# Local attention: the projections a step sooner, the transposes of q and k a step later, and the maximum between rotary and sums of squares

## Chip, cores and metric

One core of one Trainium2 chip. The metric is the device time of one execution in microseconds; before the change the median of three runs was 1717.89 us.

## The reference, cut to what matters

x has 32 batches of 128 tokens by 128 channels. Two blocks come first: a cross attention with an 8-expert feed-forward, and a second cross attention. Behind them stand two layers (DEPTH = 2) of local attention, each with a gated feed-forward. The change concerns the local attention:

```python
h = shift_token(x)                      # second half of the channels from the token before
q, k, v = split(h @ wqkv, 3)            # 8 heads of 64
q, k = l2norm(q) * qs, l2norm(k) * ksc
q, k = rotary_xpos(q, k)                # t * cos * scale + rotate_half(t) * sin * scale
sim = (q * 8) @ k.T                     # masked to a band: j <= i <= j + 64
attn = softmax(sim)
x = x + (attn @ v) @ wo                 # then shift, layer norm, gated feed-forward, and x + that
```

## The kernel before

The work is written by hand, engine by engine, as a software pipeline over the 32 batches. A step `i` runs one `body(it)` on each engine, and `it.b(lag)` is the batch `i - lag` at that step, or none outside 0 to 31. Engines execute in their written order and wait on counting semaphores (`wait_ge`, `count`). `d[...]` are tiles in SBUF, `R[0]` to `R[3]` are four PSUM slots of two banks. `pipeline` unrolls four steps per turn of the loop, and `it.m(lag, size)` picks the buffer. `it.seen(n)` and `past(b)` leave out waits that have nothing to wait for at the start.

The stages of one batch in the local attention and their lags before the change:

- lag 0: SyncE loads the shifted rows of Z into `d_zx` with two DMAs (L1697, L1698). In the first layer VectorE makes these rows of Z from X right before (L1602), in the second they are there.
- lag 1: TensorE transposes z (L1522); ScalarE copies it to `hT` high (L1574), VectorE subtracts for the low part (L1646, `d_hl`).
- lag 2: TensorE projects q, k (six matmuls) and v (three) by `passes` (L459 to L461); ScalarE squares q and k (L1549) and copies v (L1557); VectorE sums the squares (L1612), sets their floor (L1617) and makes the rotary products A (L1618) and B (L1620, two instructions); GpSimd takes the power (L1666), adds A and B (L1668) and scales k (L1671).
- lag 3: eight transposes of q and k (L1479), the copy qT (L1553), mask product and scores (L1503, L1506), the maximum (L1629) and its product `nm` (L1633), eight exponentials (L684).
- lag 4: transposes of the weights (L1488), their copy (L1562), weights times v (L1533).
- lag 5: reciprocal and `on` (L1592, L1594), its transposes (L1496) and copy (L1566), the output product (L1527), the addition to Z (L1651), and SyncE's store of shifted Z to H2 (L1703, L1704).
- lag 6: statistics of H2 (L1641, L912, L914) and their root on GpSimd (L919).

The order of a step on TensorE is: projections, transposes of q and k, of the weights, of `on`, mask and scores, transpose of z, output product, weights times v. On VectorE it is: `on`, Z, sums of squares, floor, A, B, maximum, `nm`, first statistics, `hl`, addition to Z, last statistics. `c_into_d`, `d_into_f` and `f_into_d` interleave the first and last steps of the local attention (`d`) with those of the attention before it (`c`) and of the feed-forward (`f`).

Of the kernel before, what the change touches and what calls it, by code (L numbers as in the profile page):

```python
# [7 lines left out]
F32 = mybir.dt.float32  # L8
# [8 lines left out]
NB = 32  # L17
# [95 lines left out]
def program(nc, out, x_in, ctx_in, mask_in, wq0_in, wkv0_in, wo0_in, nrm0_in, wg_in, w1e_in, w3e_in, w2e_in,  # L113
            l1_in, wqkv_in, qks_in, wol_in, lng_in, w1l_in, b1l_in, w2l_in,
            ident_in, band_in, rot_in, keyi_in, head_in):
    with ExitStack() as ctx:
# [192 lines left out]
        d["r"] = at("d_r", [128, 2, 16])  # L309
# [1108 lines left out]
        def qk_slot(it):  # L1418
            return R[2] if first_batch(it, 2) else R[0]

        def v_bank(it):
            return R[3][:, 1, :] if first_batch(it, 2) else R[1][:, 0, :]
# [21 lines left out]
        def da_tensor(e, l):  # L1444
            t, B = d, NB * l

            def body(it):
# [3 lines left out]
                b = it.b(2)  # L1451
                if b is not None:
                    x = [x[:, it.m(2, 2), :] for x in t["hT"]]
                    if first_batch(it, 3):
                        slot_free(e, l, 0)
                        slot_free(e, l, 1)
                    elif past(b - 1):
                        e.wait_ge(S("d_rot"), count(b - 1, 3, 3, base=B))
                        e.wait_ge(S("d_sq"), count(b - 1, base=B))
                    if it.seen(4):  # L1460
                        e.wait_ge(S("d_max"), nth(it.upto(4, B), 2, 2))
                    e.wait_ge(S("d_hl"), count(b, base=B))
                    for h in range(2):
                        mm = passes(e, qk_slot(it)[:, h, :], x, [w[:, 512 * h:512 * h + 512] for w in wqkv[l]])
                    mm.then_inc(S("d_qkp"), 1)
                    if first_batch(it, 2):
                        slot_free(e, l, 3)
                    if it.seen(2):
                        e.wait_ge(S("d_hl"), it.upto(2, B))
                    if it.seen(6):  # L1470
                        e.wait_ge(S("d_add"), it.upto(6, B))
                    passes(e, v_bank(it), x, [w[:, 1024:1536] for w in wqkv[l]]).then_inc(S("d_vp"), 1)
                b = it.b(3)
                if b is not None:
                    if it.seen(4):
                        e.wait_ge(S("d_exp"), it.upto(4, B))
                    e.wait_ge(S("d_key"), count(b, 3, 3, base=B))
                    for c in range(8):
                        mm = e.transpose(R[2][:, c // 4, 128 * (c % 4):128 * (c % 4) + 128],  # L1479
                                         t["A"][:, it.m(3, 2), 128 * c:128 * c + 128], ident[:])  # L1480
                    mm.then_inc(S("d_qkTp"), 1)
                b = it.b(4)
                if b is not None:
                    if it.seen(5):
                        e.wait_ge(S("d_div"), nth(it.upto(5, B), 2, 2))
                    e.wait_ge(S("d_exp"), count(b, base=B))
                    for c in range(8):
                        mm = e.transpose(R[3][:, c // 4, 128 * (c % 4):128 * (c % 4) + 128], t["p"][:, it.m(4, 2), c, :], ident[:])  # L1488
                    mm.then_inc(S("d_PT"), 1)
                b = it.b(5)  # L1490
                if b is not None:
                    if it.seen(6):
                        e.wait_ge(S("d_oTe"), it.upto(6, B))
                    e.wait_ge(S("d_div"), count(b, 2, 2, base=B))
                    for c in range(4):
                        mm = e.transpose(R[1][:, 1, 128 * c:128 * c + 128], t["on"][:, it.m(5, 2), 128 * c:128 * c + 128], ident[:])  # L1496
                    mm.then_inc(S("d_OT"), 1)
                b = it.b(3)
# [10 lines left out]
                if it.b(5) is not None or it.b(1) is not None:  # L1509
                    if it.seen(3):  # L1510
                        e.wait_ge(S("d_v"), it.upto(2, B))
                    if it.static:
                        if it.seen(3):
                            e.wait_ge(S("d_hl"), it.upto(2, B))
                        if it.seen(6):
                            e.wait_ge(S("d_add"), it.upto(6, B))
                b = it.b(1)
                if b is not None:
                    e.wait_ge(S(f"d_z_{it.m(1, 4)}"), 8 * (b + B) + 32 - 8 * it.m(1, 4))
                    if first_batch(it, 1, 1):  # L1520
                        slot_free(e, l, 2 + it.i - 1)
                    e.transpose(z_bank(it), t["z"][:, it.m(1, 4), :], ident[:]).then_inc(S("d_zT"), 1)  # L1522
                b = it.b(5)
                if b is not None:
                    e.wait_ge(S("d_oTe"), count(b, base=B))
                    for c in range(4):
                        mm = e.matmul(R[1][:, 0, 0:128], t["oT"][:, c, :], wol[:, l, c, :], start=(c == 0), stop=(c == 3))  # L1527
                    mm.then_inc(S("d_wo"), 1)
                b = it.b(4)
                if b is not None:  # L1530
                    e.wait_ge(S("d_pT"), count(b, base=B))
                    for h in range(HL):
                        mm = e.matmul(R[3][:, h // 4, 65 * (h % 4):65 * (h % 4) + 65], t["pT"][:, 4 * (h % 2) + h // 2, :],  # L1533
                                      t["v1"][:, it.m(4, 4), h, :], start=True, stop=True)
# [3 lines left out]
        def da_scalar(e, l):  # L1538
            t, B = d, NB * l

            def body(it):
                b = it.b(2)
# [460 lines left out]
```

## Time and profile before

| | |
|---|---|
| median of 3 runs | 1717.89 us (1716.89 to 1719.15) |
| profiled execution, its own time | 1718.51 us |
| span in the profile | 1716.7 us |
| TensorE matmul busy | 1499.0 us, 87% |
| VectorE busy | 1262.6 us, 74% |
| ScalarE busy | 1112.5 us, 65% |
| GpSimd busy | 893.2 us, 52% |
| mean granted TensorE clock | 0.961 of full |

Matmul ends are modelled, so a busy TensorE is not one at its peak. Steps of the local attention fill the span from about 945 to 1250 us and from about 1330 to 1640 us. An instruction that waits shows as idle time in square brackets behind it, with what ended it.

### The profile page before, as it was taken

What the parts mean: (1) busy time and instruction counts of PE and PEld (TensorE: products, weight loads), DVE (VectorE), ACT (ScalarE), POOL (GpSimd) and SP (SyncE); (2) the same over time, 40 slices, a digit from 0 to 9 for tenths busy, and PEclk for the clock granted to TensorE, in tenths of its full rate; (3) what the DMA queues carried; (4) which work ended last, traced back from release to release, by engine and by line L of the source; (5) the groups of instructions that cost most, each with busy time, mean ns of one, the idle gap of its engine ahead of it and who ended that gap; (6) DMA issues with size and microseconds to landing.
All of it is one profiled execution on the core that took longest, in us unless ns stands there. A gap on an engine that the chain in (4) does not pass through costs nothing.

```text
span 1716.7 us, 38875 instructions
## 1 busy us (share of the span) xinstructions
PE 1499.0 (87%) x12380; PEld 1238.4 (72%) x12443; DVE 1262.6 (74%) x3064; ACT 1112.5 (65%) x2628; POOL 893.2 (52%) x789
## 2 busy tenths in 40 slices
PE   4898888888859986888887799999889899999888
PEld 3777777677648865667666688888767688888766
DVE  6888888888745547777774788888755677877766
ACT  4887777777615546666665577777733677777632
POOL 4667777677540005444440677777600777777600
PEclk8999999999859997999998999999999999999999
DMA  9700000000012331000000000000000000000000
GB/s 383 282 1 11 10 9 10 10 16 10 14 36 80 86 98 40 15 15 14 15 16 5 10 16 13 15 14 13 11 11 2 5 17 14 13 15 13 11 18 37
DMA packets 75548, 61.24 MB, mean 36 GB/s; under 512 B 40257, under 2 KB 61121, under 8 KB 74689
## 3 DMA queue, kind: packets, MB, share of 16 engines
q1 hardware_dynamic: 71360, 51.69, 9.3%
q0 software_dynamic: 4096, 8.40, 1.7%
q8 instruction: 49, 0.80, 0.2%
q14 instruction: 43, 0.34, 0.1%
HBM read 21.30 MB, written 30.41 MB: 30 GB/s over the span
## 4 chain that ended last, share of the span: by engine, by line
PE 35%; DVE 33%; ACT 19%; issue 8%; POOL 3%; DMA 1%; DVEq 0%; SPq 0%; ACTq 0%; POOLq 0%
ACT d_p L684 10%; DVE slot L1629 5%; DVE d_ss L1612 5%; DVE d_B L1620 4%; DVE d_A L1618 4%; PE slot L459 4%; ACT d_sq L1549 4%; PE slot L1177 3%; PE slot L460 3%; PE slot L461 3%; PE slot L1748 3%; PE slot L546 2%; PE slot L1228 2%; ACT c_pT L1254 2%; PE slot L1048 2%
## 5 line engine op out<-in xcount | busy, mean ns | idle before, releaser
L1666 POOL TENSOR_TENSOR d_r<-d_vv,nhalf 128x16 f32<-128x16 f32 x64 | 186.2, 2909 | 209.6 <-DVE d_vv L1617 209.6
L919 POOL TENSOR_TENSOR rs<-mv,nhalf 128x1 f32 (+1 forms) x160 | 96.9, 605 | 301.4 <-DVE mv L914 221.2
L684 ACT ACTIVATE d_p<-slot,d_nm,d_r 128x128 f32<-128x128 f32 x512 | 185.9, 468 | 49.5 <-DVE d_nm L1633 49.5
L684 ACT ACTIVATE a_p<-slot,a_nm,a_rq 128x77 f32<-128x77 f32 x512 | 164.0, 429 | 35.4 <-DVE a_nm L708 35.4
L1668 POOL TENSOR_TENSOR d_A<-d_A,d_B 128x1024 f32<-128x1024 f32 x64 | 151.4, 2365 | 0.0
L1612 DVE TENSOR_REDUCE d_ss<-d_sq 128x16 f32<-128x1024 f32 x64 | 78.1, 1220 | 98.4 <-ACT d_sq L1549 98.4
L1533 PE MATMUL slot<-d_v,d_pT 128*128 128x65 f32 x1024 | 121.4, 272 | 0.0
L684 ACT ACTIVATE c_p<-slot,c_nm 128x77 f32<-128x77 f32 x512 | 117.5, 362 | 4.3 <-DVE c_nm L1287 4.3
L1533 PEld LDWEIGHTS slot<-d_v,d_pT 128*128 128x128 f32 x1024 | 119.6, 192 | 0.0
L1254 ACT ACTIVATE c_pT<-slot 77x1024 f32<-77x1024 f32 x64 | 65.5, 1023 | 78.3 <-PE slot L1177 78.3
L974 POOL TENSOR_TENSOR a_rq<-a_vvq,nhalf 128x16 f32<-128x16 f32 x32 | 93.4, 2920 | 0.0
L1629 DVE TENSOR_REDUCE slot<-slot 128x8 f32<-128x1024 f32 x64 | 78.9, 1233 | 12.3 <-PE slot L1506 9.2
L1549 ACT ACTIVATE d_sq<-slot 128x1024 f32<-128x1024 f32 x64 | 67.7, 1058 | 24.1 <-PE slot L461 24.0
L1387 POOL DMA_INDIRECT c_yg<-answers,c_gi x64 | 63.7, 995 | 36.7 <-POOL c_gi L1383 25.5
L1506 PEld LDWEIGHTS slot<-d_qT 64*128 64x128 f32 x1024 | 62.4, 188 | 27.5 <-issue 27.5
L1620 DVE TENSOR_TENSOR d_B<-slot,T 128x512 f32<-128x512 f32 x128 | 81.7, 679 | 0.0
L1776 ACT ACTIVATE f_gl<-slot,b1l 128x512 f32<-128x512 f32 (+1 forms) x48 | 32.9, 685 | 72.5 <-PE slot L461 71.1
L1177 PE MATMUL slot<-ident,c_p 128*77 128x128 f32 x512 | 72.5, 287 | 7.4 <-ACT c_pT L1254 7.4
L1553 ACT ACTIVATE d_qT<-slot 128x1024 f32<-128x1024 f32 x64 | 65.7, 1027 | 19.8 <-PE slot L1479 19.8
L1527 PE MATMUL slot<-wol,d_oT 128*128 128x128 f32 x512 | 74.0, 287 | 4.6 <-ACT d_oT L1566 4.6
L1618 DVE TENSOR_TENSOR d_A<-slot,T 128x1024 f32<-128x1024 f32 x64 | 77.9, 1217 | 0.0
L570 PE MATMUL slot<-a_kb,a_qT 128*128 128x154 f32 x512 | 77.4, 294 | 0.4 <-DVE a_pT L807 0.4
(282 smaller groups left out, 4558.1 us busy)
## 6 DMA issues: line engine op xcount, KB each, us to landing
routed<-zero SPq DMA_DIRECT2D x2, 9216.0 KB, 48.9
b_x<-routed SPq DMA_DIRECT2D x80, 64.0 KB
answers<-b_y SPq DMA_DIRECT2D x40, 128.0 KB
X<-in_x SPq DMA_DIRECT2D x2, 1024.0 KB, 7.3
d_zx<-Z SPq DMA_DIRECT2D x64, 32.0 KB
H<-Z SPq DMA_DIRECT2D x64, 32.0 KB
out<-f_o SPq DMA_DIRECT2D x8, 256.0 KB, 2.0
d_zx<-Z SPq DMA_DIRECT2D x64, 31.8 KB
```

Source lines behind the costliest of these rows:

```text
L684: i = e.activation(t["p"][:, h, :], R[slot][:, k // nbank, nk * (k % nbank):nk * (k % nbank) + nk], ACT.Exp, bias=t["nm"][:, h:h + 1], sca ...
L919: return e.tensor_tensor(rs[:, bass.ds(b, 1)], mv[:, bass.ds(b, 1), 1:2].rearrange("p a b -> p (a b)"), nhalf[:, 0:1], ALU.pow)
L1177: mm = e.transpose(R[1][0:SK, k // 4, 128 * (k % 4):128 * (k % 4) + 128], t["p"][:, it.m(5, 2), 8 * half + k, :], ident[:])
L1254: e.activation(t["pT"][0:SK, 8 * half:8 * half + 8, :].rearrange("p (a c) t -> p a (c t)", a=2), R[1][0:SK, :, :], ACT.Copy).then_inc(S((" ...
L1533: mm = e.matmul(R[3][:, h // 4, 65 * (h % 4):65 * (h % 4) + 65], t["pT"][:, 4 * (h % 2) + h // 2, :], t["v1"][:, it.m(4, 4), h, :], start= ...
L1549: e.activation(t["sq"][:].rearrange("p (a b) -> p a b", a=2), qk_slot(it)[:], ACT.Square).then_inc(S("d_sq"), 1)
L1612: e.tensor_reduce(t["ss"][:, p, :], t["sq"][:].rearrange("p (h d) -> p h d", d=DL), AX.X, ALU.add)\
L1618: e.tensor_tensor(A, qk, T1[:, l, :, :].unsqueeze(2).to_broadcast([128, 2, HL, DL]), ALU.mult)
L1620: i = e.tensor_tensor(Bt[:, :, :, 32 * h:32 * h + 32], qk[:, :, :, 32 - 32 * h:64 - 32 * h], T2[:, l, :, 32 * h:32 * h + 32].unsqueeze(2). ...
L1629: e.tensor_reduce(R[0][:, 0, 0:8], R[2][:].rearrange("p a (j k) -> p a j k", k=128), AX.X, ALU.max, negate=True)\
L1666: e.tensor_tensor(t["r"][:, p, :], t["vv"][:, p, :], nhalf[:, 0:16], ALU.pow).then_inc(S("d_key"), 1)
L1668: e.tensor_tensor(t["A"][:, p, :], t["A"][:, p, :], t["B"][:, p, :], ALU.add).then_inc(S("d_key"), 1)
```

## The change

In the local attention:

- The projections of q, k and v run at lag 1, in the same step as the transpose of z, and behind the scores and the transposes of `on`. The squares and the copy of v stand last on ScalarE.
- VectorE still makes rotary and sums at lag 2, now A and B first, then `hl`, maximum and `nm`, then sums of squares and floor, then Z, statistics and the addition to Z.
- Everything from the transposes of q and k on has a lag one greater (4 to 7 for 3 to 6), so that `d_r` has four buffers instead of two, and a layer has one more step with work in it.
- TensorE's order is: transposes of q and k, of the weights, of z, mask and scores, transposes of `on`, projections, output product, weights times v.
- GpSimd adds A and B before the power instead of after it.
- The small results move in PSUM: the maximum from `R[0]` to `R[1][:, 0]`, z and the output product from `R[1][:, 0]` to `R[1][:, 1]`, the bank of the transposes of `on`. The waits follow; new are those of A on `d_qkTp`, of the transposes of `on` on `d_hl`, of the projection of v on `d_v` and `d_max`, and of its copy on `d_PV`.
- At the edges the third step of `d` comes behind the last of `c`, and a step of the feed-forward moves one step of `d` on.

The diff cut to its core: TensorE (transposes of q and k, of the weights, of z, of `on`, then the projections), ScalarE, VectorE, GpSimd and the edges. Removed lines stand only where no moved block is meant.

```diff
-        d["r"] = at("d_r", [128, 2, 16])
+        d["r"] = at("d_r", [128, 4, 16])
...
-            if first_batch(it, 1, 1):
-                return R[2 + it.i - 1][:, 0, 128:256]
-            return R[1][:, 0, 128:256]
+            return R[2][:, 0, 128:256] if first_batch(it, 1) else R[1][:, 1, 128:256]
...
+                b = it.b(4)
+                if b is not None:
+                    if it.seen(5):
+                        e.wait_ge(S("d_exp"), it.upto(5, B))
                     e.wait_ge(S("d_key"), count(b, 3, 3, base=B))
...
+                b = it.b(5)
...
+                b = it.b(1)
+                if b is not None:
+                    if first_batch(it, 1):
+                        slot_free(e, l, 2)
+                    if first_batch(it, 2):
+                        slot_free(e, l, 1)
+                    if it.seen(7):
+                        e.wait_ge(S("d_add"), it.upto(7, B))
+                    e.wait_ge(S(f"d_z_{it.m(1, 4)}"), 8 * (b + B) + 32 - 8 * it.m(1, 4))
+                    e.transpose(z_bank(it), t["z"][:, it.m(1, 4), :], ident[:]).then_inc(S("d_zT"), 1)
+                b = it.b(4)
...
+                b = it.b(6)
+                if b is not None:
+                    if it.seen(7):
+                        e.wait_ge(S("d_add"), it.upto(7, B))
+                    if it.seen(1):
+                        e.wait_ge(S("d_hl"), it.upto(1, B))
+                    e.wait_ge(S("d_div"), count(b, 2, 2, base=B))
+                    for c in range(4):
+                        mm = e.transpose(R[1][:, 1, 128 * c:128 * c + 128], t["on"][:, it.m(6, 2), 128 * c:128 * c + 128], ident[:])
+                    mm.then_inc(S("d_OT"), 1)
...
+                    x = [x[:, it.m(1, 2), :] for x in t["hT"]]
+                    if first_batch(it, 2):
+                        slot_free(e, l, 0)
+                    elif past(b - 1):
+                        e.wait_ge(S("d_rot"), count(b - 1, 1, 3, base=B))
+                    e.wait_ge(S("d_hl"), count(b, base=B))
+                    for h in range(2):
+                        mm = passes(e, qk_slot(it, 1)[:, h, :], x, [w[:, 512 * h:512 * h + 512] for w in wqkv[l]])
+                    mm.then_inc(S("d_qkp"), 1)
+                    if first_batch(it, 1):
+                        slot_free(e, l, 3)
+                    elif not first_batch(it, 2):
+                        e.wait_ge(S("d_v"), count(b - 1, base=B))
+                    if it.seen(4):
+                        e.wait_ge(S("d_max"), nth(it.upto(4, B), 2, 2))
+                    passes(e, v_bank(it), x, [w[:, 1024:1536] for w in wqkv[l]]).then_inc(S("d_vp"), 1)
...
+                    e.activation(t["sq"][:].rearrange("p (a b) -> p a b", a=2), qk_slot(it, 1)[:], ACT.Square).then_inc(S("d_sq"), 1)
                     e.wait_ge(S("d_vp"), count(b, base=B))
+                    if past(b - 4):
...
+                b = it.b(2)
+                if b is not None:
+                    e.wait_ge(S("d_sq"), count(b, base=B))
+                    if past(it.i - 4):
+                        e.wait_ge(S("d_qkTp"), count(it.i - 4, base=B))
+                    qk = qk_slot(it, 2)[:].rearrange("p a (h d) -> p a h d", d=DL)
+                    A = t["A"][:, p, :].rearrange("p (a h d) -> p a h d", a=2, d=DL)
+                    Bt = t["B"][:, p, :].rearrange("p (a h d) -> p a h d", a=2, d=DL)
+                    e.tensor_tensor(A, qk, T1[:, l, :, :].unsqueeze(2).to_broadcast([128, 2, HL, DL]), ALU.mult)
...
+                    e.tensor_tensor(t["hT"][1][:, m, :], z_bank(it), t["hT"][0][:, m, :].bitcast(F32), ALU.subtract)\
+                        .then_inc(S("d_hl"), 1)
+                b = it.b(4)
+                if b is not None:
+                    e.wait_ge(S("d_S"), count(b, base=B))
+                    if it.seen(2):
+                        e.wait_ge(S("d_v"), it.upto(2, B))
+                    e.tensor_reduce(R[1][:, 0, 0:8], R[2][:].rearrange("p a (j k) -> p a j k", k=128), AX.X, ALU.max, negate=True)\
+                        .then_inc(S("d_max"), 1)
+
+                    e.wait_ge(S("d_max"), count(b, 1, 2, base=B))
+                    e.tensor_tensor(t["nm"][:].rearrange("p (a j) -> p a j", a=2), R[1][:, 0, 0:8].rearrange("p (a j) -> p a j", a=2),
+                                    t["r"][:, it.m(4, 4), 0:8].rearrange("p (j a) -> p a j", a=2), ALU.mult).then_inc(S("d_max"), 1)
+                b = it.b(2)
+                if b is not None:
+                    e.tensor_reduce(t["ss"][:, p, :], t["sq"][:].rearrange("p (h d) -> p h d", d=DL), AX.X, ALU.add)\
+                        .then_inc(S("d_rot"), 1)
+                    e.wait_ge(S("d_rot"), count(b, 2, 3, base=B))
+                    if past(it.i - 4):
+                        e.wait_ge(S("d_key"), count(it.i - 4, 2, 3, base=B))
+                    e.tensor_scalar(t["vv"][:, p, :], t["ss"][:, p, :], 1e-24, None, ALU.max).then_inc(S("d_rot"), 1)
...
-                    e.wait_ge(S("d_rot"), count(b, 2, 3, base=B))
-                    if past(it.i - 4):
-                        e.wait_ge(S("d_exp"), count(it.i - 4, base=B))
-                    e.tensor_tensor(t["r"][:, p, :], t["vv"][:, p, :], nhalf[:, 0:16], ALU.pow).then_inc(S("d_key"), 1)
+                    e.wait_ge(S("d_rot"), count(b, 1, 3, base=B))
+                    e.tensor_tensor(t["A"][:, p, :], t["A"][:, p, :], t["B"][:, p, :], ALU.add).then_inc(S("d_key"), 1)
                     e.wait_ge(S("d_rot"), count(b, 3, 3, base=B))
-                    e.tensor_tensor(t["A"][:, p, :], t["A"][:, p, :], t["B"][:, p, :], ALU.add).then_inc(S("d_key"), 1)
+                    if past(b - 4):
+                        e.wait_ge(S("d_exp"), count(b - 4, base=B))
+                    e.tensor_tensor(t["r"][:, it.m(2, 4), :], t["vv"][:, p, :], nhalf[:, 0:16], ALU.pow).then_inc(S("d_key"), 1)
...
             step(NB, 4, d, 0)
             step(NB, 4, d, 1)
             step(NB, 4, c, NB + 4)
-            step(NB, 4, d, 2)
             step(NB, 4, c, NB + 5)
             step(NB, 4, c, NB + 6)
+            step(NB, 4, d, 2)
...
+            step(NB, 4, d, NB + 4)
             if split:
                 step(NG, 2, f, 1, [0], 1)
-                step(NB, 4, d, NB + 4)
+                step(NB, 4, d, NB + 5)
                 step(NG, 2, f, 1, [1, 2], 1)
             else:
-                step(NB, 4, d, NB + 4)
+                step(NB, 4, d, NB + 5)
                 step(NG, 2, f, 1)
-            step(NB, 4, d, NB + 5)
             step(NB, 4, d, NB + 6)
```

## Rows read from the trace of the kernel before

**Rows 1.** Busy time in stretches: us, PE, PEld, DVE, ACT, POOL busy (instructions), clock, DMA.

```profile
1150.00:1200.00 50.00, 49.52 (x393) 41.98 (x397) 41.52 (x80) 37.13 (x74) 37.45 (x22) 1.00 0.06 14
...
1450.00:1500.00 50.00, 49.66 (x393) 42.06 (x398) 39.82 (x76) 37.90 (x74) 36.44 (x21) 1.00 0.06 14
```

**Rows 2.** Timeline of one step, first layer: start us, us, engine, line, operation.

```profile
1184.67 1.09 PE L1479 MATMUL slot<-ident,d_A 128*128 128x128 f32 x8
...
1185.64 1.22 DVE L1612 TENSOR_REDUCE d_ss<-d_sq 128x16 f32<-128x1024 f32 x1 [1.23 <-ACT d_sq L1549]
...
1186.88 0.13 PEld L1503 LDWEIGHTS slot<-bandb,identb 128*128 128x128 bf16 x2
1187.00 0.17 DVE L1617 TENSOR_SCALAR d_vv<-d_ss 128x16 f32<-128x16 f32 x1
1187.08 1.22 DVE L1618 TENSOR_TENSOR d_A<-slot,T 128x1024 f32<-128x1024 f32 x1
...
1187.33 2.91 POOL L1666 TENSOR_TENSOR d_r<-d_vv,nhalf 128x16 f32<-128x16 f32 x1 [2.49 <-DVE d_vv L1617]
...
1187.43 1.16 PE L1506 MATMUL slot<-d_qT 64*128 64x128 f32 x16
...
1188.21 1.28 DVE L1620 TENSOR_TENSOR d_B<-slot,T 128x512 f32<-128x512 f32 x2
...
1188.77 1.16 PE L1527 MATMUL slot<-wol,d_oT 128*128 128x128 f32 x8
1189.53 1.23 DVE L1629 TENSOR_REDUCE slot<-slot 128x8 f32<-128x1024 f32 x1
...
1189.76 1.90 PE L1533 MATMUL slot<-d_v,d_pT 128*128 128x65 f32 x16
...
1190.20 2.36 POOL L1668 TENSOR_TENSOR d_A<-d_A,d_B 128x1024 f32<-128x1024 f32 x1
1190.79 0.17 DVE L1633 TENSOR_TENSOR d_nm<-slot,d_r 128x8 f32<-128x8 f32 x1
...
1191.32 0.27 DVE L1646 TENSOR_TENSOR d_hTl<-slot,d_hTh 128x128 fp32r<-128x128 f32 x1
...
1191.71 0.19 PEld L459 LDWEIGHTS slot<-wqkv0h,d_hTl 128*128 128x128 f32 x1 [0.19 <-issue]
1191.74 0.47 PE L459 MATMUL slot<-wqkv0h,d_hTl 128*128 128x512 f32 x1
...
1192.02 0.56 DVE L914 TENSOR_TENSOR mv<-agg,eps 128x2 f32 x1
...
1193.34 0.43 DVE L1602 TENSOR_SCALAR Z<-X,mv,rs  x1
...
1193.75 1.06 ACT L1549 ACTIVATE d_sq<-slot 128x1024 f32<-128x1024 f32 x1
1193.95 0.86 PEld L1479 LDWEIGHTS slot<-ident,d_A 128*128 128x128 f32 x8 [0.32 <-ACT d_p L684]
...
1194.76 0.65 SPq L1698 DMA_DIRECT2D d_zx<-Z  x1
```

**Rows 3.** Timeline where the first layer begins: first load of z, its reader, first `nm`.

```profile
928.09 0.77 SPq L1698 DMA_DIRECT2D d_zx<-Z  x1
...
932.18 0.45 PE L1522 MATMUL slot<-ident,d_zx 128*128 128x128 f32 x1 [7.58 <-DMA d_zx<-Z]
...
959.84 0.17 DVE L1633 TENSOR_TENSOR d_nm<-slot,d_r 128x8 f32<-128x8 f32 x1
```

**Rows 4.** Timeline where the first layer ends: second store to H2 and the reader that waits.

```profile
1251.80 0.67 SPq L1704 DMA_DIRECT2D H<-Z  x1
...
1255.36 0.29 DVE L1641 BATCH_NORM_STATS2 st<-H 128x6 f32<-128x128 f32 x1 [2.29 <-DMA H<-Z]
```

**Rows 5.** Timeline in the first cross attention: a power on GpSimd beside a VectorE product.

```profile
79.09 2.92 POOL L974 TENSOR_TENSOR a_rq<-a_vvq,nhalf 128x16 f32<-128x16 f32 x1
81.00 0.80 DVE L691 TENSOR_TENSOR a_p<-a_p,a_rc 128x616 f32<-128x616 f32 x1
```

More of the change, by code:

```diff
@@ L1450, in body @@
                     e.wait_ge(S("d_con"), 7)
-                b = it.b(2)
+                b = it.b(4)
                 if b is not None:
[L1453 to L1476, printed above, removed]
+                    if it.seen(5):
+                        e.wait_ge(S("d_exp"), it.upto(5, B))
                     e.wait_ge(S("d_key"), count(b, 3, 3, base=B))
@@ L1479, in body @@
                         mm = e.transpose(R[2][:, c // 4, 128 * (c % 4):128 * (c % 4) + 128],
-                                         t["A"][:, it.m(3, 2), 128 * c:128 * c + 128], ident[:])
+                                         t["A"][:, it.m(4, 2), 128 * c:128 * c + 128], ident[:])
                     mm.then_inc(S("d_qkTp"), 1)
[L1482 to L1489, printed above, removed]
                 b = it.b(5)
@@ L1492, in body @@
                     if it.seen(6):
[L1493 to L1498, printed above, removed]
+                        e.wait_ge(S("d_div"), nth(it.upto(6, B), 2, 2))
+                    e.wait_ge(S("d_exp"), count(b, base=B))
+                    for c in range(8):
+                        mm = e.transpose(R[3][:, c // 4, 128 * (c % 4):128 * (c % 4) + 128], t["p"][:, it.m(5, 2), c, :], ident[:])
+                    mm.then_inc(S("d_PT"), 1)
+                b = it.b(1)
[9 more added lines that the diff above has]
+                b = it.b(4)
                 if b is not None:
@@ L1685, in body @@
             def body(it):
-                if it.static and l > 0 and it.i in (0, 4, 5):
-                    e.wait_ge(S("f_add"), count((0, 1, NG - 1)[(0, 4, 5).index(it.i)]))
+                if it.static and l > 0 and it.i in (0, 4, 6):
+                    e.wait_ge(S("f_add"), count((0, 1, NG - 1)[(0, 4, 6).index(it.i)]))
                 b = it.b(0)
@@ L1725, in body @@
                         else:
+                            e.wait_ge(S("d_v"), count(last))
                             e.wait_ge(S("d_oTe"), count(last))
@@ L1741, in body @@
                         if first_batch(it, 2):
-                            e.wait_ge(S("d_max"), count(last, 2, 2))
                             e.wait_ge(S("f_con"), l + 1)
@@ L1756, in body @@
                         if first_batch(it, 0):
[L1757 removed]
+                            e.wait_ge(S("d_rot"), count(last, 1, 3))
                             e.wait_ge(S("d_sq"), count(last))
```

149 lines of the change are left out of this document (51 added, 98 removed).

## Prediction

> **What bounds the kernel now.** I read the busy times by stretches first, then one step of the local attention instruction by instruction, then the places where the loads and the first step are to be seen. In both local attentions TensorE is busy for 49.5 to 49.7 of 50 us at the full granted clock (2.4 GHz), in the first (around 1150) as in the second (around 1450) [rows 1]. So it looks like a TensorE bound, but the busy time is modelled, and the reader should check it against a chain that closes. One step shows one: VectorE has waited 1.23 us for ScalarE's squares when it starts the sums of squares. Followed through the step [rows 2]: sums of squares 1185.64, floor 1187.00, rotary A 1187.08, B 1188.21, maximum 1189.53, `nm` 1190.79, eight exponentials and then the squares at 1193.75, whose next reader starts 1.17 later. That is 1.36 + 0.08 + 1.13 + 1.32 + 1.26 + 2.96 + 1.17 = 9.28 us. The mean over 25 steps is (1190.79 - 959.84) / 25 = 9.24 us [rows 2, 3]. The squares stand between the exponentials and the rotary, so the loop passes through two engines and leaves TensorE a little slack.
>
> **What the change removes.** The work stays the same, instruction for instruction; only order and lag change, and one step per layer is added to the pipeline. The squares of a batch are now read a step later, and the maximum comes before the sums, so the 9.28 us chain is gone. What is left of the exponential loop, counted from the start of the transposes of q and k: 2.21 to the first weights of the mask product, 0.55 to the scores, 1.16 of scores, 0.04, 1.26 to `nm`, 2.96 of exponentials: 8.2 us. That no longer bounds.
>
> **TensorE by itself in the new order.** Behind the two groups of transposes stands only the small transpose of z, so the mask product waits for the copy of qT at 2.21, where before the transposes of `on` filled that time. Then 0.55, scores 1.09 to the next group, `on` 0.49 (four transposes at the 0.11 of the eight in A's row and the start of a stalled group), nine projection matmuls 2.1 (1191.74 to 1193.95 less the wait for the exponentials), output product 0.9 (1188.77 to 1189.76 less its wait), and weights times v 1.75 [rows 2]. Sum 9.05 us, 0.19 under now.
>
> **The chain that can stand above it.** A may start only when A's slot has been transposed (the new wait on `d_qkTp`), at 1.13. A to B 1.13, B to the next 1.32, residual `hl` 0.27, hand-over to TensorE 0.12 (1191.59 to 1191.71): 3.97 instead of the 3.85 at which the transposes of `on` could start. They must wait for `hl`, as both use the same bank. With 0.49, 2.1, 0.9 and 1.75 behind it the step is 9.2 us [rows 2]. Lower end 9.05, upper 9.3 (another dispatch of a wait or two at about 0.1 each). I take 9.19, a gain of 0.05.
>
> **What the move does to the load of z.** This decides my forecast. In the first layer, row block b of Z is made on VectorE at step b (L1602), goes through SyncE's two DMAs into `d_zx`, and is transposed at step b + 1. Before, it is made early in the step (right behind `on`) and read late, between the scores and the output product of the next step, more than 10 us on. After, it is made behind maximum, `nm`, sums and floor, and read ahead of the mask product and scores, on which the next maximum hangs. So there is a new loop. From the start of the transpose of z: 0.69 to the scores (0.11, then 0.55 and a few hundredths), 1.16 of scores, 0.04, 1.26 to `nm`, 0.09 to the sums (no wait between them), 1.31 to the floor (1.36 in the row; a bit less with its own wait alone), 0.3 to Z (an estimate; floor to A takes 0.08, but Z's addresses are worked out first, and `on` to Z took 0.61), 1.42 from Z's start to the second DMA issue (1193.34 to 1194.76), landing, and 0.05 to TensorE [rows 2]. Without landing 6.3 us.
>
> The landing is not shown in the steady step, as nobody waits for it there. Bounds from the two waits that exist: the same-shaped store to H2, issued at 1251.80, releases its reader at 1255.36, 3.56 us; the first load of z, issued at 928.09, releases the transpose at 932.18, 4.09 us, as the first of several [rows 3, 4]. I take 3.7, nearer the store, whose queue is as quiet. The loop is then 6.3 + 3.7 = 10.0 us, 0.76 more than now; with 3.56 and the shortest dispatch 9.65, with 4.09 and the longest 10.4. In the other clock: Z would be issued at 8.3 and land at 12.0, wanted at 9.2 + 2.1 = 11.3, so the new loop binds unless the landing is under about 2.9 us.
>
> The Trainium skill (SBUF — State Buffer, The DMA setup-cost knee) gives a transfer a roughly fixed 2 us. By that the loop would be 8.3 us and z in time; by the rows it is 10.0. No row supports 2 us for this pair, so I keep the rows and count the rule as the first rival.
>
> In the second layer Z exists already; SyncE issues the load behind the store to H2 of the step before, about a step ahead of the need, so it is hidden there; uncovered it would cost the same 0.8 us per step. The waits added on ScalarE for `d_PV` and on TensorE for `d_v` and `d_max` name events more than a microsecond past: nothing, and at most a dispatch of 0.1 if one stands bare. SyncE issues the same four DMAs per batch; the store to H2 comes one step later and still lands before its statistics. GpSimd is busy 37.45 of 50 us [rows 1], 6.9 us per step, and stays so, with a whole step of slack for the keys.
>
> **Ends of the stage.** Each layer gets a step more. In the second, the chain A, B, projections, squares (about 5.5 us) fills two steps before the first scores; I put the first `nm` 5 us later. In the first layer those fill steps carry the z loop too (0.95 for transpose, copy and residual, then sums to landing: 7.7 us each), and the projections of batch 0 stand ahead of the tail of the attention before: 9 us later (5 to 11; now `nm` of batch 0 is at 959.84, 27.7 us behind the first transpose of z [rows 3]). At the other end the steps without projections are short (8.3 instead of 9.24), 1.5 us back per layer.
>
> **Sum.** First layer 28 steps x 0.76 = +21.3, second 28 x -0.05 = -1.4, fill +9 and +5, drain -3: +31 us. The profiled execution took 1718.5 us, so 1749; the median of the runs lies 0.6 lower: 1748.
>
> **Rivals.** A change of 0.2% (3.4 us) is about what a measurement here can tell.
> (1) The load of z lands in time (under 2.9 us). Both layers go at 9.19: 56 x -0.05 = -2.8, fill +5 +5, drain -3: about 1722. Against: 3.56 and 4.09 [rows 3, 4]. Range 1716 to 1726. It is where the figure of the Trainium skill would put it.
> (2) Faster: z in time and A early enough, so that `hl` ends before TensorE has finished the scores. It decides from 0.12 us less on the chain A, B, `hl`. 56 x -0.19 = -10.6 and fill of 2 us: 1709. For: TensorE's sum, and 49.5 of 50 busy; against: A's new wait.
> (3) Much slower: Z's subtraction and the statistics are blocked by GpSimd's power (2.91 us), which starts 0.16 after the floor's end (1187.33). The statistics' addition took 0.56 and ended with GpSimd's addition of 1190.20 to 1192.56 [rows 2], so such blocking exists. It would put 2.6 us on the z loop, 73 us, and about 1 us on each step of the second layer, 28: near 1850. The Trainium skill (SBUF — State Buffer, Who interferes with whom) says that VectorE with two SBUF inputs, or in a 2-port mode, and a GpSimd instruction that reads SBUF block one another for the whole instruction. Against: a VectorE product with two SBUF inputs took 0.80 us wholly inside a power of the same shape, 2.92 us [rows 5].
> (4) The z loop binds but is shorter, with TensorE's clock unharmed and a fill of 5: 1730 to 1737, the low side of my case.
>
> **Chances.** z loop as forecast 0.74, rival 1 0.08 (over half of it within 0.2%), rival 2 0.06, rival 3 0.04, rival 4 0.06, anything else 0.02. The main case by itself is 1734 to 1760: 28 x (9.65 to 10.4 less 9.24) is 11 to 32, the ends +-4, the second layer +-3. The range that leaves out no more than 2 in 10 is 1730 to 1762. Faster 0.07, same 0.06, slower 0.87.
>
> **What would show it.** Right: in the first local attention a step of 10.0 us, TensorE idle 0.7 to 1.2 us before each transpose of z with the DMA of `d_zx` as releaser, busy under 47 of 50 us; in the second 9.1 to 9.3 and no such wait; ScalarE's squares no longer waited for. Wrong: no DMA wait at z; a step in the second layer as long as in the first (then the cause is on the engines, not the load); Z or the statistics lasting over 1 us.

## The result and the profile after

The median went from 1718.52 us (before, run beside it on the same chip; 1716.89 to 1727.70) to 1744.44 us (1743.52 to 1745.62, four runs), a ratio of 1.0136 with a 95% interval of 1.0115 to 1.0158. The profiled execution took 1743.91 us, its span is 1742.1.

Busy times by stretches answer to [rows 1]: matmul, weights, VectorE, ScalarE and GpSimd busy, granted clock, DMA.

```profile
1150.00:1200.00 50.00, 45.69 (x361) 38.82 (x363) 38.10 (x76) 36.50 (x71) 34.66 (x22) 1.00 0.06 13
...
1450.00:1500.00 50.00, 48.80 (x400) 42.52 (x406) 39.58 (x77) 39.62 (x75) 37.90 (x24) 1.00 0.07 15
```

The two layers, alike before, are no longer alike. In the first TensorE lost 3.8 us of 50 at an unchanged clock. In the second 400 matmuls ran in place of 393: it is the faster one now. The page's chain of work that ended last names the newcomer:

```profile
PE 52%; DVE 22%; issue 8%; DMA 7%; ACT 6%; POOL 3%; SPq 1%; DVEq 0%; POOLq 0%; ACTq 0%
```

DMA held 1% of that chain before. One step of the first layer, in order of time (start, duration, engine, line, operation, idle time before it and its releaser), answers to [rows 2]:

```profile
1122.55 0.33 PE L1475 MATMUL slot<-ident,d_zx 128*128 128x128 f32 x1 [0.58 <-DMA d_zx<-Z]
...
1123.24 1.16 PE L1484 MATMUL slot<-d_qT 64*128 64x128 f32 x16
1124.45 1.23 DVE L1610 TENSOR_REDUCE slot<-slot 128x8 f32<-128x1024 f32 x1 [0.93 <-PE slot L1484]
1125.72 0.17 DVE L1614 TENSOR_TENSOR d_nm<-slot,d_r 128x8 f32<-128x8 f32 x1
1125.80 1.21 DVE L1618 TENSOR_REDUCE d_ss<-d_sq 128x16 f32<-128x1024 f32 x1
...
1127.15 0.17 DVE L1623 TENSOR_SCALAR d_vv<-d_ss 128x16 f32<-128x16 f32 x1
1127.44 0.35 DVE L1630 TENSOR_SCALAR Z<-X,mv,rs  x1
...
1128.80 0.67 SPq L1688 DMA_DIRECT2D d_zx<-Z  x1
1132.56 0.14 PEld L1475 LDWEIGHTS slot<-ident,d_zx 128*128 128x128 f32 x1 [1.00 <-DMA d_zx<-Z]
```

Read from one transpose of z to the next it closes: 0.69 to the scores, 1.21 to the maximum, 1.27 to `nm`, 0.08 to the sums of squares, 1.35 to the floor, 0.29 to Z, 1.36 to the second issue, 3.76 until TensorE goes on: 10.01 us. The waits of 1000 to 1240 us (total, times, longest), and then those of 1400 to 1600:

```profile
DVE slot L1610 <- PE slot L1484: 22.0, 24, 0.9
...
PEld slot L1475 <- DMA d_zx<-Z: 21.4, 24, 1.0
```

```profile
DVE d_rc L1581 <- PE slot L1525: 23.4, 22, 1.4
...
DVE slot L1610 <- PE slot L1484: 4.8, 23, 0.3
```

In the second layer no engine waits for the load, and the maximum waits 0.2 us a step for the scores in place of 0.9.

The product `nm` comes 64 times and makes a clock for the whole stage:

```profile
967.63 0.17 DVE L1614 TENSOR_TENSOR d_nm<-slot,d_r 128x8 f32<-128x8 f32 x1
...
1244.76 0.17 DVE L1614 TENSOR_TENSOR d_nm<-slot,d_r 128x8 f32<-128x8 f32 x1
...
1274.84 0.17 DVE L1614 TENSOR_TENSOR d_nm<-slot,d_r 128x8 f32<-128x8 f32 x1
...
1375.42 0.17 DVE L1614 TENSOR_TENSOR d_nm<-slot,d_r 128x8 f32<-128x8 f32 x1
...
1627.32 0.17 DVE L1614 TENSOR_TENSOR d_nm<-slot,d_r 128x8 f32<-128x8 f32 x1
...
1657.63 0.17 DVE L1614 TENSOR_TENSOR d_nm<-slot,d_r 128x8 f32<-128x8 f32 x1
```

These are batches 0, 28 and 31 of each layer. In the same way for every kernel, in us, from its one profiled execution ("step" is the mean of 28; "to layer 2" runs from batch 31 to the next layer's batch 0; "end" from the last `nm` to the end of the span):

| kernel | first `nm` | step, layer 1 | last 3 | to layer 2 | step, layer 2 | last 3 | end |
|---|---|---|---|---|---|---|---|
| before | 959.8 | 9.24 | 32.2 | 92.9 | 9.25 | 30.6 | 83.6 |
| after | 967.6 | 9.90 | 30.1 | 100.6 | 9.00 | 30.3 | 84.5 |
| e1, Z behind `nm` | 969.5 | 9.00 | 28.7 | 100.4 | 8.99 | 30.3 | 84.5 |
| e2, before, Z late | 957.7 | 10.26 | 33.9 | 92.9 | 9.24 | 30.6 | 83.7 |
| e3, one load | 967.9 | 8.99 | 30.1 | 100.5 | 9.00 | 30.3 | 84.5 |
| e4, memset | 966.8 | 10.04 | 29.3 | 100.5 | 9.00 | 30.8 | 84.3 |
| e5, starts | 960.7 | 9.00 | 28.7 | 98.0 | 9.00 | 28.7 | 84.6 |
| e6, starts and ends | 958.0 | 9.00 | 27.7 | 98.5 | 9.04 | 27.7 | 83.8 |
| e7, before, Z last | 958.8 | 9.24 | 32.1 | 92.9 | 9.25 | 30.6 | 83.6 |
| e8, sums twice | 966.4 | 11.35 | 30.3 | 99.5 | 9.07 | 31.8 | 84.2 |
| e9, before, all moved | 950.4 | 9.24 | 29.8 | 101.6 | 9.25 | 28.5 | 92.0 |
| e10, `hl` first | 968.1 | 9.04 | 29.9 | 98.2 | 9.00 | 30.3 | 84.3 |
| e11, before, start moved | 950.4 | 9.23 | 30.2 | 97.6 | 9.24 | 32.1 | 83.6 |
| e12, as e6 | 955.0 | 8.99 | 27.7 | 98.3 | 8.99 | 29.3 | 83.8 |

After less before: +7.8, 28 x 0.66 = +18.5, -2.1, +7.7, 28 x -0.25 = -7.1, -0.3, +0.9; together 25.4, the difference of the spans.

The first column also holds what comes ahead of the local attention. Its first Z, which stands ahead of every edit here, started anywhere from 923.2 to 931.1 us (927.0 in before, 927.2 in after, 929.2 in e1). Counted from there, the first `nm` comes after 32.8 us in before, 40.4 in after, 40.4 in e1, 40.2 in e10, 29.6 in e5, 31.3 in e6, 29.6 in e12, 25.3 in e9 and 27.2 in e11. e6 and e12 are the same kernel, so 1.7 us there are no effect of an edit; nor are the 1.6 between their last three steps of layer 2 (27.7 and 29.3, at a mean granted clock of 1.00 and of 0.86 in the last).

### The profile page after: what moved, and what is told of

It reads as the page before. It is cut to its first block, busy times and chain, and to the rows that moved or that the text cites. A ratio compares the mean times of both kernels' runs of the same rounds, so it can differ in the third digit from the quotient of the medians.

```text
span 1742.1 us, 38893 instructions
## 1 busy us (share of the span) xinstructions
PE 1494.5 (86%) x12380; PEld 1236.7 (71%) x12443; DVE 1256.2 (72%) x3064; ACT 1122.9 (64%) x2628; POOL 895.2 (51%) x789
## 4 chain that ended last, share of the span: by engine, by line
PE 52%; DVE 22%; issue 8%; DMA 7%; ACT 6%; POOL 3%; SPq 1%; DVEq 0%; POOLq 0%; ACTq 0%
DMA d_zx<-Z 7%; PE slot L459 5%; PE slot L1484 4%; PE slot L461 4%; PE slot L460 4%; PE slot L1177 3%; PE slot L1525 3%; PE slot L546 3%; PE slot L1738 2%; PE slot L1228 2%; DVE slot L1610 2%; DVE d_ss L1618 2%; PE slot L1464 2%; ACT c_pT L1254 2%; PE slot L1048 2%
## 5 line engine op out<-in xcount | busy, mean ns | idle before, releaser
L1464 PE MATMUL slot<-ident,d_p 128*128 128x128 f32 x512 | 70.6, 281 | 14.7 <-DVE d_on L1583 6.7
L1549 ACT ACTIVATE d_oT<-slot 128x512 f32<-128x512 f32 x64 | 38.3, 598 | 69.7 <-PE slot L1495 69.7
## 6 DMA issues: line engine op xcount, KB each, us to landing
d_zx<-Z SPq DMA_DIRECT2D x64, 31.8 KB
```

## Experiments on the z loop

**e1: Z behind `nm`** (after, one block moved)

```diff
+                (Z of batch b(0), L1630)
                 b = it.b(2)
                 ... ss (L1618), vv (L1623)
-                (Z of batch b(0), L1630)
```

> The changed kernel with one block moved on VectorE: Z of the batch to be loaded (L1630) is computed right behind the product nm (L1614) instead of behind the floor vv (L1623), which is about 1.35 us sooner in each step of the first layer. Theory (z loop): the first layer's steps are held by the loop z transposed, scores, maximum, nm, Z, two issues, landing 3.76; without the 1.35 it has 8.65, below the 9.04 of TensorE's own work, so the wait of the z transpose for its load is gone, the steps go from 9.92 to 9.0 to 9.1, and the whole from 1744 to some 1718 to 1724. The second layer doesn't change (it computes no Z). Rival (the changed order of the maximum and the sums is itself what costs, or GpSimd's power holds VectorE's work): nothing changes by over 3 us. Rival (the load is slow by itself in this stage): the wait stays, with over 4 us from the issue to its landing.

Measured: 1718.58 us, ratio to before 0.9994 (0.9976 to 1.0013). The step fell from 9.90 to 9.00, and the transpose of z waits for nothing, with 4.03 us from the second issue to it:

```profile
1123.98 0.65 SPq L1688 DMA_DIRECT2D d_zx<-Z  x1
...
1128.01 0.27 PE L1475 MATMUL slot<-ident,d_zx 128*128 128x128 f32 x1
```

The second layer did not move. So the whole loss in the first layer's steps was this one position in VectorE's order. The engines' other work is the same in both kernels. Z itself takes 0.53 to 0.61 us here, not 0.35: it starts some 0.5 us before the end of GpSimd's addition of A and B and ends 0.09 behind it. The room in the loop covers that.

**e3: one load for z** (after; the token shift of z is left out)

```diff
-                    e.dma_start(d["z"][:, m:m + 1, 0:64], Z[:, bass.ds(b, 1), 0:64])...
-                    e.dma_start(d["z"][1:128, m:m + 1, 64:128], Z[0:127, bass.ds(b, 1), 64:128])...
+                    e.dma_start(d["z"][:, m:m + 1, :], Z[:, bass.ds(b, 1), :])...
```

> The changed kernel with z fetched by one transfer of 128x128 instead of two (the second brought half of the columns one token lower: this kernel leaves that token shift of the local layers out). The theory of the z loop has the second issue in the loop, 0.68 us behind the first: the first layer's step shrinks from 9.92 to about 9.25, the whole by 18 to 20 us, to about 1725. If the single transfer lands later than either of the two did (twice the bytes), less. The second layer's steps stay at 9.04. Rival (loads don't set the step): under 3 us of change.

Measured: 1713.46 us, 0.9958 (0.9942 to 0.9973); step 8.99, not 9.25. The expectation took only the second issue's 0.68 out of the loop. The landing shrank too:

```profile
1122.77 0.52 SPq L1687 DMA_DIRECT2D d_zx<-Z  x1
...
1126.25 0.27 PE L1475 MATMUL slot<-ident,d_zx 128*128 128x128 f32 x1
```

TensorE begins 3.48 us after the issue and has not waited. Where a reader did wait, the DMA issues of this kernel (KB each, median us to landing) have

```profile
d_zx<-Z SPq DMA_DIRECT2D x64, 64.0 KB, 1.9
```

So the direction holds and the size was wrong: one transfer with rows of 512 bytes lands much sooner than a pair with rows of 256, one of them to the next partition. At the first layer's start, where a reader waits in both kernels, the two waits end 2.04 and 1.85 us after the issue in e3, 3.87 and 3.72 after the second issue in after.

**e4 and e8: more work ahead of Z** (after; a memset of 128x512 behind the floor, and the sums of squares computed once more ahead of themselves, both into a tile that nobody reads)

```diff
+                    e.memset(d["pad"][:], 0.0)                                        # e4, behind vv
+                    e.tensor_reduce(d["pad"][:], t["sq"]..., AX.X, ALU.add)           # e8, ahead of ss
```

> The changed kernel with one more instruction on VectorE, a memset of a 128x512 tile that nobody reads, behind the floor vv and so ahead of Z, in the steps of both layers. It should take 0.2 to 0.7 us. Theory (z loop): the first layer's steps grow by just its duration (slope 1; 28 steps, so 28 times it, +6 to +20 us), and the second layer's steps, which TensorE's work of 9.04 bounds with VectorE busy for some 7 of them, stay. Rival (VectorE as a whole bounds both layers): both layers grow alike. Rival (neither): no growth.

> The changed kernel with one more instruction on VectorE ahead of the sums of squares, in the steps of both layers: the same sums once more, into a tile that nobody reads; a row of such a sum is 1.21 us long. Theory (z loop, slope 1): Z and so the load start 1.2 us later in each step, the first layer's steps go from 9.90 to 11.1, the whole grows by 28 times 1.2, some 32 to 36 us (with the ends of the layer), to 1776 to 1782; in the second layer, where VectorE had some 1.9 us of room in 9.0, the steps grow by under 0.3. Rival (VectorE's total work bounds both layers): both grow alike by 0.5 to 1.2 a step.

Measured for e4: 1746.69 us, 1.0157 (1.0119 to 1.0195). The memset took 0.48, as expected, but the step grew by only 0.14:

```profile
1158.62 0.17 DVE L1624 TENSOR_SCALAR d_vv<-d_ss 128x16 f32<-128x16 f32 x1
1158.85 0.48 DVE L1625 MEMSET d_pad<- 128x512 f32 x1
...
1159.25 0.17 DVE L1632 TENSOR_SCALAR Z<-X,mv,rs  x1
...
1160.35 0.65 SPq L1690 DMA_DIRECT2D d_zx<-Z  x1
```

Z starts 0.34 later behind the floor than in after (0.63 for 0.29) and lasts 0.17 in place of 0.35, so it ends 0.16 later, and the second issue comes 0.08 later (1.73 behind the floor in place of 1.65). The memset hid part of Z's own start. "28 times its duration" was wrong: a dose is what it adds to the chain, 0.1 to 0.2 here, and the 0.14 a step is of that size; whether the slope is 1 this run is too small to tell. The second layer did not grow.

Measured for e8: 1789.42 us, 1.0416 (1.0386 to 1.0445), more than the 1776 to 1782 expected. Past the first four, 16 of the 24 steps took 10.9 to 11.1 us, 1.1 more than the same steps of after, and the second sum put 1.12 (from its start to the next, 1169.04 to 1170.16) on the chain; the other 8 took 12.2 to 12.6. Those 8 are just the steps with a mean granted clock of 0.86; each of the 16 has 1.00. In one stretch of five steps it was 0.93, in after 1.00:

```profile
1150.00:1200.00 50.00, 40.65 (x297) 33.76 (x296) 36.95 (x68) 29.88 (x57) 29.95 (x20) 0.93 0.06 12
```

So the slope is 1 on this larger dose in the steps at the full clock, and a second cost came with it, 1.1 to 1.6 us in each of the 8: TensorE, idle for longer in each step, ran part of the time at the lower clock level (1.2 GHz). The second layer grew by 0.07 a step. VectorE's total work bounds neither layer.

**e2 and e7: a late Z in the order of before** (before; Z moved from behind `on` to behind `nm`, and to the very end of the step)

> The kernel before with one block moved: Z of the batch to be loaded is computed near the end of VectorE's step, just ahead of the statistics of the sums, instead of right behind the product on. Theory (z loop): in the kernel before the transpose of z comes behind the scores and a whole set of transposes later, and is read in the next step, so some microseconds of room are there: the time stays within 4 us of 1718. Rival (a late Z costs in any order of the tensor engine): the steps of the first layer grow by up to 0.9 us, the whole by up to 25.

> The kernel before with Z computed as the very last thing of VectorE's step, even later than in the run that had it behind nm and lost 30 us. Theory (there Z fell under GpSimd's add, 2.35 us long: it took 1.45 us instead of 0.43, and hl, on which the projections wait, came that much later): at the end of the step GpSimd is in its product or idle, Z takes 0.35, hl is not held, the steps of the first layer stay at 9.2 to 9.3 and the whole at 1715 to 1725, although z is loaded later still. Rival (a late load of z costs in the order before too): at least as slow as that run, 1747 to 1758, with a wait for the load of z in the trace.

e2 surprised me: 1753.55 us, 1.0204 (1.0168 to 1.0239), with steps 1.02 longer: slower even than the rival said (0.9 a step, 25 in all). But no engine waited for the load of z. The rows show another cause:

```profile
1152.09 2.35 POOL L1668 TENSOR_TENSOR d_A<-d_A,d_B 128x1024 f32<-128x1024 f32 x1
...
1153.07 1.45 DVE L1633 TENSOR_SCALAR Z<-X,mv,rs  x1
...
1154.65 0.27 DVE L1646 TENSOR_TENSOR d_hTl<-slot,d_hTh 128x128 fp32r<-128x128 f32 x1
...
1154.97 0.50 PE L459 MATMUL slot<-wqkv0h,d_hTl 128*128 128x512 f32 x1 [1.05 <-DVE d_hTl L1646]
```

Z lasted 1.45 us and ended 0.08 after GpSimd's addition of A and B (1154.44). The low part `hl` came behind it, and TensorE stood 1.05 us before the projections. e7 put Z later still, at the end of the step: 1717.30 us, 1.0011 (0.9992 to 1.0031), steps of 9.24, with Z started only 0.07 before the end of the addition and as short as alone:

```profile
1152.22 2.36 POOL L1668 TENSOR_TENSOR d_A<-d_A,d_B 128x1024 f32<-128x1024 f32 x1
...
1154.51 0.34 DVE L1652 TENSOR_SCALAR Z<-X,mv,rs  x1
```

The projections are not behind it, and the second issue comes 3.13 us behind `nm`, in e2 2.74. So lateness of the load costs nothing in the old order, and e2 lost its time to Z being held until the addition ended, with `hl` queued behind. The Trainium skill (SBUF — State Buffer, Who interferes with whom) says that a VectorE instruction in a 2-port mode and a GpSimd instruction block each other on a shared pair of ports; e2's 1.45 for 0.34, ending with the addition, agrees, though no row shows in which mode Z runs. In after this does not happen at Z (0.35 in the steady steps), since Z stands next to the power.

## Experiments on the ends

In after, the first layer begins with TensorE idle for the first load, while the tail of the attention before it, ready, is queued behind the projections:

```profile
932.21 0.45 PE L1475 MATMUL slot<-ident,d_zx 128*128 128x128 f32 x1 [7.40 <-DMA d_zx<-Z]
...
933.35 0.79 PE L459 MATMUL slot<-wqkv0h,d_hTl 128*128 128x512 f32 x1 [0.69 <-DVE d_hTl L1603]
...
937.36 1.27 PE L1177 MATMUL slot<-ident,c_p 128*77 128x128 f32 x8
```

The second begins with projections that wait for `hl`, which VectorE computes behind A and B, and that then take 0.63 apiece in place of 0.39, at a granted clock of 0.50 (1358 to 1366):

```profile
1358.65 0.77 PE L459 MATMUL slot<-wqkv1h,d_hTl 128*128 128x512 f32 x1 [3.29 <-DVE d_hTl L1603]
```

**e10: `hl` first; e5: the starts rearranged; e6 and e12: the ends too** (all on e1)

```diff
+                early = it.static and it.i < 4          # e10, e5, e6: hl ahead of on, A and B
+                if early:
+                    low(it)
...
-            step(NB, 4, d, 1)                            # e5, e6
             step(NB, 4, c, NB + 4)
+            step(NB, 4, d, 1)
...                                                       # e5, e6: Z of batches 0 to 3 in step 0
-            step(NG, 2, f, 0)                            # e6
             step(NB, 4, d, NB + 2)
+            step(NG, 2, f, 0)
```

> The kernel with Z behind nm, with one edit besides: in the four first steps of each layer VectorE computes hl ahead of A and B. Theory (TensorE's waits of 2.4 to 3.3 us for hl in those steps lengthen the fill): from nm(31) of the first layer to nm(0) of the second 98.0 instead of 100.4, some 2 us less at the start of the first layer, the last steps as they were, so 3 to 6 us less than 1717 in all, and the rest of the gain of the version with the whole start rearranged, some 8 us, belongs to the order of the steps at the first layer's start. Rival (the gain in the second layer's start came from the order of the steps, which was changed only in the first layer): 100.4 stays.

> The kernel with Z behind nm, and the start of both layers rearranged: the step NB+4 of the stage before the first layer goes ahead of the layer's step 1 (TensorE stood still for 7.4 us there, waiting for the first load of z, with that stage's transposes ready behind it); Z of the batches 0 to 3 are computed together in step 0, so that their loads start at once; and in the four first steps of each layer VectorE computes the low part hl ahead of A and B, not behind them (TensorE waited 3.3 and 2.4 us for it in the second layer, and then ran the projections at half clock). Theory (the fill costs by these three waits): nm(0) of the first layer 8 to 13 us earlier, that of the second 3 to 5 us after its predecessor stage, steady steps 9.0 as in the kernel with Z behind nm; the whole 1700 to 1707. Rival (the fill is bound by the chain through GpSimd's add, power and product, 6.3 us a batch): under 4 us of gain. Rival (longer waits only move: the projections come when the clock is at half, and nothing is gained in the second layer).

> As the kernel with the rearranged start, and besides at the end of each layer the dense stage's first step goes behind the layer's step NB+2 instead of ahead of it: there its four normalised copies, 1.11 us each group, kept VectorE from rc and on, and TensorE stood still 2.3 us for the transposes of p. Theory: the three last steps of each layer go from some 9.6 to 10 us to 8.3 to 9, so 2 to 4 us less per layer, and the whole 4 to 8 us less than the kernel with the rearranged start. Rival (the work only moves into the next step, which then ends later): no change within 2 us.

e10: 1717.56 us, 0.9969 (0.9953 to 0.9985). That is 0.25% under the ratio of e1, some 4 us, as expected, but the two intervals overlap. From layer to layer 98.2, as expected, but nothing at the first start (40.2 us from the first Z for 40.4), and the step behind the first `nm` took 9.72 for 8.58. The wait of 3.29 is 0.96 now; the next batch's projections then wait longer:

```profile
1339.53 0.79 PE L459 MATMUL slot<-wqkv1h,d_hTl 128*128 128x512 f32 x1 [5.36 <-DVE d_B L1606]
```

They need the slot from which B is still read. Of waits of 3.3 and 2.4 us, 2.2 remained as a gain, and not all of it need be waiting: the mean granted clock from layer to layer rose from 0.92 to 0.97. The rival of e5, that waits only move, is half right.

e5: 1702.54 us, 0.9916 (0.9888 to 0.9944): first `nm` 10.7 earlier than in e1 counted from the first Z (8.8 by the table), as expected; 98.0 between the layers, 2.4 less where 3 to 5 were expected. e6: 1702.02 us, 0.9900 (0.9869 to 0.9931). The last three steps fell from 28.7 to 27.7 in both layers, less than the 2 to 4 us expected per layer, and the medians of e5 and e6 are 0.5 us apart where 4 to 8 were expected. That is what the rival said, no change within 2 us. e12, the same kernel once more: 1698.74 us, 0.9884 (0.9860 to 0.9908), 1.1% under before.

**e9 and e11: the same moves on the kernel before** (e9: the order of the starting steps, Z of batches 0 to 3 in step 0, and the dense stage's first step moved; e11 without the last)

> The kernel before with the rearrangements that are open to it too: the step NB+4 of the stage before ahead of the layer's step 1, Z of the batches 0 to 3 in step 0, and the dense stage's first step behind the layer's step NB+2. It asks how much of the gain of the last version is the change itself. Theory (the ends and the steady steps are separate accounts): the start of the first layer and the two ends give 4 to 9 us, the steps stay at 9.24, so 1708 to 1713, and the rearranged version of the changed kernel (1702) stays 6 to 11 us ahead. Rival (all the gain was in the ends): this kernel comes to 1703 or less.

> The kernel before with only the first layer's start rearranged (the step NB+4 of the stage before ahead of the layer's step 1, Z of the batches 0 to 3 in step 0). In the run that also moved the dense stage's first step, the start gave 9.6 us and the last steps 2 each, but from nm(31) on each layer's end lost 8.7, at a granted clock of 0.54. Theory (separate accounts): without that move only the 9.6 remain, 1708 to 1712, and the changed kernel with its rearrangements stays 5 to 9 us ahead. Rival (the 8.7 came from the start's edit): this kernel stays near 1717.

> The version with Z behind nm, the start of both layers and the end rearranged, once more and beside the kernel before with its own start rearranged: 1699 to 1705 again, 0.990 of the kernel before, and 0.4 to 0.6 per cent under that other kernel (56 steps of 9.00 in place of 9.24 are 13.3 us, of which the longer fill of two layers takes back about half). Rival (the change itself is worth nothing once both are rearranged): the two within 3 us.

e9: 1721.84 us, 0.9993 (0.9977 to 1.0008): outside what I expected. The start gave 7.5 counted from the first Z (9.4 by the table) and the last steps 2.4 and 2.1, but 8.7 and 8.4 were lost behind each layer's last `nm`. There TensorE ran at a low clock:

```profile
1248.00:1258.00 10.00, 8.87 (x34) 7.83 (x35) 1.73 (x6) 0.93 (x3) 0.55 (x1) 0.54 0.04 8
```

e11: 1711.95 us, 0.9960 (0.9944 to 0.9976). It keeps a gain at the start (5.6 counted from the first Z, 9.4 by the table), yet loses 4.7 between the layers with code that is there as in before. Behind the last `nm` of its first layer it too has a low clock; before, in the same 12 us, has the full one:

```profile
1239.00:1251.00 12.00, 9.43 (x52) 8.85 (x51) 2.96 (x13) 4.41 (x10) 1.11 (x2) 0.66 0.05 12
```

```profile
1251.00:1263.00 12.00, 8.22 (x64) 7.39 (x64) 3.44 (x13) 5.82 (x12) 1.11 (x2) 1.00 0.06 12
```

Before has its low stretch a step sooner: its last step in front of that `nm` (1236.94 to 1250.59) takes 13.65 us at a mean granted clock of 0.75, and the same step of e11 (1227.31 to 1238.96) 11.65 at 1.00, with the same code and the same TensorE wait in it (2.56 and 2.55, for `f_xn`). So e11 wins 2.0 there and loses 4.7 behind it, 2.7 net. Likewise 2.0 of the 2.4 that e9 won in these steps, and 4.7 of the 8.7 that it lost behind them, needn't come from the moved step; how much of the rest does is open. e12 ran beside e11 and is 13.2 us (0.8%) under it, more than the 5 to 9 expected. By the table, 28 x (9.23 - 8.99) + 28 x (9.24 - 8.99) = 13.7 comes from the steps, the later first `nm` takes 4.6 back, the last steps give 5.3 and what follows them takes 0.9. Counted from the first Z the later `nm` takes 2.4 back, not 4.6. So with the starts rearranged in both, the changed order itself is worth some 8 to 11 us in these two profiled executions; how much of the 5.3 it would keep without the moved end wasn't run, and part of it is the clock (e11's last step of the second layer took 13.60 us at 0.75).

## Why the prediction was right

**The z loop** (predicted 10.0, +21.3 us; measured 9.90 a step, +18.5) is shown: e1 removes it by moving one instruction, e3 by a shorter load, e8 lengthens it by what it adds; the dose of e4 was too small to tell. Its terms came out at 0.69, 1.21, 1.27, 0.08, 1.35, 0.29, 1.36 and 3.76 for 0.69, 1.20, 1.26, 0.09, 1.31, 0.3, 1.42 and 3.75. That one step is 10.01 us; the 24 steps past the first four run from 9.81 to 10.03 with a mean of 9.92, and three of the first four take 9.4, which makes 9.90.

**The landing** of 3.7 from the two waits of [rows 3, 4] was the deciding choice, and 3.76 was measured (3.72 to 3.78 in the 28 waits of the first layer). The Trainium skill's 2 us (SBUF — State Buffer, The DMA setup-cost knee), rival 1, fits e3's single load, 1.9, and not this pair. The Trainium skill (DMA: Bandwidth & Descriptors, Specifications) adds that transfers under 512 bytes are done by read-modify-write. No run here shows that: number of transfers, size of row and change of partition were changed together, so which of them costs the 1.9 us is open.

**The second layer** (predicted 9.19 and -1.4; measured 9.00 and -7.1) is the mis-sized term; it also lies outside the 9.1 to 9.3 that I had named as the sign of being right. I let the chain A, B, `hl` set the transposes of `on` at 3.97 us from the start of the step. Measured, that chain ends before TensorE is through with the scores:

```profile
1459.49 1.04 PE L1455 MATMUL slot<-ident,d_A 128*128 128x128 f32 x8
...
1462.24 1.16 PE L1484 MATMUL slot<-d_qT 64*128 64x128 f32 x16
1462.98 0.28 DVE L1603 TENSOR_TENSOR d_hTl<-slot,d_hTh 128x128 fp32r<-128x128 f32 x1
...
1463.34 0.66 PE L1495 MATMUL slot<-ident,d_on 128*128 128x128 f32 x4
```

`hl` ends at 3.77, the transposes start at 3.85, which is TensorE's own time: 1.10 behind the scores, as in the first layer (1123.24 to 1124.34), where `hl` had ended 0.82 us before. From B to what follows it is 1.19, not the 1.32 that I had taken from a row in which the follower, the maximum, has a semaphore wait of its own. So TensorE, with its one wait for the copy of qT, bounds the step: that part of rival 2 came true. My sum for it was 9.05, though its terms as listed add up to 9.09; measured, 2.75, 1.10, 0.41, 2.16, 0.89 and 1.73 make 9.04. I also left out that the transposes of p wait 0.4 us a step for `on`; it is hidden, as the mask product behind them needs the copy of qT, which ends at 1461.60, 0.05 before the weights of that product.

**The ends** (predicted +9, +5, -3) measured +7.8 (+7.6 from the first Z), +7.7, -2.4. That the last comes so near is partly luck: before's 32.2 for its last three steps holds a stretch at the lower clock, as does after's 30.1 (its 12.72 us step at 0.87). Where both orders ran these steps at the full clock, e11 took 30.2 and e1 28.7, which is the 1.5 per layer that I had forecast. The second start was under-sized: I had not seen that `hl` stands behind A and B there, nor that the clock would drop; with `hl` first (e10) 2.2 of it went. Sum predicted 31, measured 25.4. The errors of -2.8 (z loop), -5.7 (second layer), -1.2 (first start) and +2.7 (second start) partly cancel and leave the -5.6.

**Rival 3** (GpSimd's power blocks Z and the statistics) is out: Z took 0.35 in the steady steps and `mv` (L914), with two SBUF inputs, 0.16 inside the power, 54 times. The blocking that rival 3 describes holds here beside the addition (`mv` 0.47 to 1.83 in before) and not beside the power. **Rival 4** (a shorter loop, 1730 to 1737) is out with the loop at 9.9 to 10.

## What to carry to other kernels

When a reader moves earlier in a step, follow the loop through its producer as well: queue order, each issue and the landing. Take the landing from a wait of the same shape. If such a loop binds, the cheapest cure may be the producer's place, here one instruction moved by two places for some 25 us; but look at what GpSimd does at the new place. And keep steady steps and ends as separate accounts: here the steps gained 14 us and the deeper pipeline's starts took it back until their order was mended too.

## Not expected of the hardware

- Two transfers of rows of 256 bytes within SBUF, one to the next partition, landed 3.72 to 3.87 us after the second issue (after); one transfer of 512-byte rows, as many bytes as both, in 1.9 (e3, few waits).
- A VectorE instruction with two operands per partition (Z) that starts under GpSimd's addition of two 128x1024 tiles ends with it: 1.45 us in place of 0.34 (e2), 0.6 in the steps of e1 and 2.41 at its first layer's start. The maximum (1.23) and the sums of squares (1.21) took as long under that addition as elsewhere, and beside GpSimd's power, which lasts 2.9 us, Z took its 0.35.
- With a memset of 0.48 us ahead of it Z itself took 0.17 in place of 0.35 (e4).
- Code that is the same in before and e11 took 92.9 and 97.6 us, at a granted clock of 1.00 and of 0.66 in its first 12 us, and the step in front of it 13.65 and 11.65, at 0.75 and 1.00. The two kernels differ only at the first layer's start, some 290 us earlier. Why TensorE got the lower of its two levels (1.2 and 2.4 GHz) ahead of that `nm` in the one and behind it in the other stays open; a few us between two kernels at a stage's end can come from it alone.
